# Routing weights of a mixture-of-experts stage: broadcast rows read from device memory in place of a picking matmul

**Profile.** One profiled execution on the slowest core, in us unless ns is written; L12 is line 12 of the kernel. 1 busy time (PEld: TensorE's weight loads), 2 busy tenths in 40 slices (PEclk: granted clock), 3 DMA queues, 4 the chain that ended last, 5 costly groups with the idle time before them and its releaser, 6 DMA issues. The chain is left out here.

```text
span 2138.9 us, 65491 instructions
## 1 busy us (share of the span) xinstructions
PE 1901.4 (89%) x28518; PEld 1190.4 (56%) x28528; DVE 1400.1 (65%) x2413; ACT 1256.8 (59%) x1783; POOL 248.4 (12%) x279
## 2 busy tenths in 40 slices
PE   8899999999998586999699999999999997757888
PEld 5577777777755453333356566565666655445333
DVE  3677777777636655555578888887887884455444
ACT  3477777777733552222278778777777876355222
POOL 4000000000031511111001001001001100041000
PEclk8999999999999687999799999999999999869999
DMA  4455545544300200111644544554554450120110
GB/s 141 107 134 131 130 132 132 140 123 126 74 3 10 52 4 23 40 36 30 131 84 84 94 84 92 93 89 94 88 93 94 84 77 8 15 49 3 39 30 30
DMA packets 63929, 161.63 MB, mean 76 GB/s; under 512 B 21796, under 2 KB 26020, under 8 KB 63268
## 3 DMA queue, kind: packets, MB, share of 16 engines
q1 hardware_dynamic: 61828, 154.33, 33.7%
q10 hardware_dynamic: 1824, 3.20, 0.7%
HBM read 68.13 MB, written 1.05 MB: 32 GB/s over the span
## 5 line engine op out<-in xcount | busy, mean ns | idle before, releaser
L603 ACT ACTIVATE Pb<-ps 128x1024 f32<-128x1024 f32 (+2 forms) x640 | 634.2, 1002 | 206.6 <-PE ps L552 158.4
L675 DVE TENSOR_REDUCE MX<-ps 128x2 f32<-128x804 f32 (+1 forms) x386 | 368.8, 986 | 59.9 <-PE ps L519 58.7
L572 PE MATMUL ps<-Pb,V 128*17 128x64 f32 (+1 forms) x13312 | 360.0, 248 | 9.0 <-issue 4.1
L677 DVE TENSOR_REDUCE MX<-ps 128x1 f32<-128x402 f32 (+1 forms) x512 | 278.0, 571 | 101.4 <-PE ps L523 91.6
L572 PEld LDWEIGHTS ps<-Pb,V 128*17 128x17 f32 (+1 forms) x13312 | 256.3, 97 | 96.0 <-issue 63.4
L519 PE MATMUL ps<-KST,QW 50*128 50x402 bf16 (+1 forms) x1024 | 176.6, 340 | 24.0 <-ACT V L622 17.2
L552 PE MATMUL ps<-QW,KST 50*128 50x128 bf16 (+1 forms) x3328 | 165.5, 219 | 30.0 <-ACT Pb L603 29.4
L503 PE MATMUL ps<-W,CT 128*128 128x128 f32 (+1 forms) x1144 | 168.1, 286 | 1.1 <-ACT V L622 1.1
L552 PEld LDWEIGHTS ps<-QW,KST 50*128 50x128 bf16 (+1 forms) x3328 | 101.0, 96 | 113.2 <-ACT Pb L603 84.0
L495 PE MATMUL ps<-CT,W 128*128 128x402 f32 (+1 forms) x352 | 146.6, 541 | 18.5 <-DMA CT<-ctxT 12.0
L523 PE MATMUL ps<-KST,QW 96*128 96x402 bf16 (+1 forms) x512 | 154.1, 339 | 4.8 <-issue 2.2
(11 more groups left out here) (232 smaller groups left out, 2697.8 us busy)
## 6 DMA issues: line engine op xcount, KB each, us to landing
CT<-ctxT SPq DMA_DIRECT2D x44, 800.5 KB, 5.0
KST<-HL SPq DMA_DIRECT2D x320, 100.1 KB, 3.0
KST<-C SPq DMA_DIRECT2D x320, 100.1 KB, 3.0
ABO<-ctxT SPq DMA_DIRECT2D x10, 800.5 KB, 5.5
T<-ctxT SPq DMA_DIRECT2D x10, 800.5 KB, 4.4
KST<-HL SPq DMA_DIRECT2D x128, 50.0 KB, 2.7
KST<-C SPq DMA_DIRECT2D x128, 50.0 KB, 2.7
CT<-experts SPq DMA_DIRECT2D x32, 192.0 KB, 2.3
```

Source lines behind the costliest of these rows:

```text
L572: mm = nc.tensor.matmul(ps[32 * quad:32 * quad + m, SUM, oc:oc + nh * S], V[0:n, b % 2, tile, v0:v0 + m], Pb[0:n, buffer(b, x), ti * att.W ...
L603: nc.scalar.activation(Pb[0:n, buffer(b, x), 0:banks * 512].rearrange("p (a c) -> p a c", a=banks), score_banks(b, x)[0:n, 0:banks, :], AC ...
L675: nc.vector.reduce_max(MX[:, b % 2, 2 * j:2 * j + 2], work(job)[:, :, 0:n], AX.X).then_inc(freed["dve"], 1)
L677: nc.vector.reduce_max(MX[:, b % 2, j:j + 1], work(job)[:, 0:n], AX.X).then_inc(freed["dve"], 1)
```

**Timings so far.**

| | before |
|---|---|
| time, median of 3 runs | 2155.56 us (2146.95 to 2160.63) |
| the profiled execution's own time | 2140.7 us |
| its span | 2138.9 us |
| TensorE matmul busy | 1901.4 us (89%) |
| VectorE busy | 1400.1 us (65%) |
| ScalarE busy | 1256.8 us (59%) |
| granted clock from 834 to 1012 us, where the 64 units run | 0.99 to 1.00 |
| TensorE busy in those 178 us | 176.3 us |
| VectorE busy in them | 90.6 us |
| DMA share in them | 0.11 to 0.13 |

**Computes.**

```python
scores = sigmoid(xf @ gate_weight.T)                     # 2048 tokens x 32 experts
...                                                      # 4 of 8 groups, then the top 6 experts
tw = jnp.take_along_axis(scores, topk_idx, axis=1)
tw = tw / (tw.sum(-1, keepdims=True) + 1e-20) * 2.5
combine = zeros((T, 32)).at[arange(T)[:, None], topk_idx].add(tw)
for gu, dn, c in experts:                                # all 32, every token
    routed += c[:, None] * ((silu(xf @ gu[:64].T) * (xf @ gu[64:].T)) @ dn.T)
out = routed + (silu(xf @ shared_gate_w.T) * (xf @ shared_up_w.T)) @ shared_down_w.T
```

**Patch.** The routing weights are turned by fp32 matmuls against the identity into four PSUM banks, copied to SBUF as 32 rows, and stored once to a tensor in device memory. For each item two DMAs read a row of 1024 weights each and write it to 64 partitions; there are two such buffers. VectorE's second product takes them from SBUF. The matmul that picked the weights, its tables and their loads are gone, and the queue of SyncE now issues, in order, the weights of an item and then the experts of the item two later.

```diff
 def bass_perceiver_kernel(nc, xT, ctxT, wpack, bpack, experts, picks, trees, outT):
+    ROUTED = nc.dram_tensor("routed", (E, N), F32, kind="Internal").ap()
...
-            CBS = area(NT * E).bitcast(BF16).rearrange("p (t e) -> p t e", t=NT)
-            CTT = HL[0:2 * E, 0, :]
+            BYE = C[0:E, :]
+            RW = Pb[:, 2:4, :]
...
+            turned_banks = (6, 7, 0, 1)
...
-                link(nc.vector.tensor_scalar(TW, TW, ROUTE_SCALE, None, ALU.mult))
-                link(nc.vector.tensor_copy(CBS[:, :, 0:E], TW))
-                nc.vector.tensor_tensor(CBS[:, :, E:2 * E], TW, CBS[:, :, 0:E], ALU.subtract).then_inc(s["parts"], 1)
+                nc.vector.tensor_scalar(TW, TW, ROUTE_SCALE, None, ALU.mult).then_inc(s["parts"], 1)
...
-                eng.wait_ge(s["turned"], 1)
-                for i in range(2):
-                    nc.scalar.activation(CTT[:, i * 1024:(i + 1) * 1024], ps[0:2 * E, 6 + i, :].bitcast(BF16), ACT.Copy
-                                         ).then_inc(s["weights"], 1)
+                for i, bank in enumerate(turned_banks):
+                    eng.wait_ge(s["turned"], i + 1)
+                    nc.scalar.activation(ck(BYE, i), ps[0:E, bank, :], ACT.Copy).then_inc(s["weights"], 1)
...
+            spreads = [sem(f"moe_weights{i}") for i in range(2)]
+            stored = sem("moe_weights_stored")
...
-                    eng.wait_ge(s["weights"], 2)
...
-                            nc.tensor.matmul(ps[:, 2 + 2 * k + cc, :], WP[:, slot, a, k * D:(k + 1) * D],
-                                             ck(XP[:, b, :], 2 * sweep + cc), start=(i == 0), stop=(i == 2))
-                    mm = nc.tensor.matmul(ps[:, 6 + cc, :], HL[0:2 * E, 1, slot * 128:(slot + 1) * 128],
-                                          ck(CTT, 2 * sweep + cc), start=True, stop=True)
+                            mm = nc.tensor.matmul(ps[:, 2 + 2 * k + cc, :], WP[:, slot, a, k * D:(k + 1) * D],
+                                                  ck(XP[:, b, :], 2 * sweep + cc), start=(i == 0), stop=(i == 2))
...
+                if slot is None and not sweep:
+                    eng.wait_ge(s["weights"], NC)
...
-            def dve_item(sweep, item, shared=False):
...
                         ins.then_inc(s["mid"], 1)
+                        if cc == 0:
+                            eng.wait_ge(spreads[buffer], (sweep * (NI - 1) + item - 1 - buffer) * 16 + 32)
                         eng.wait_ge(s["mid"], unit(sweep, item, cc) + 1 - 2 * (sweep + 1))
-                        ins = nc.vector.tensor_tensor(h, h, ps[:, 6 + cc, :], ALU.mult)
+                        ins = nc.vector.tensor_tensor(h, h, RW[:, buffer, cc * CH:(cc + 1) * CH], ALU.mult)
                     ins.then_inc(s["hid"], 1)
...
-            def sp_item(sweep, item, slot):
-                if not isinstance(item, int):
-                    eng.wait_ge(s["down"], unit(sweep, item, 0) - 2 * SLOTS + 2)
-                elif sweep:
-                    eng.wait_ge(s["down"], unit(sweep, item, 0) - 2 * SLOTS)
+            def sp_experts(sweep, item):
+                slot = (item - 1) % SLOTS
+                if sweep or item > SLOTS:
+                    eng.wait_ge(s["down"], unit(sweep, item, 0) - 2 * SLOTS + (2 if item > SLOTS else 0))
                 eng.dma_start(CT[:, slot // 2, slot % 2 * 3 * D:(slot % 2 + 1) * 3 * D], experts[item - 1]
                               ).then_inc(loads[slot], 16)
-                eng.dma_start(HL[0:2 * E, 1, slot * 128:(slot + 1) * 128], picks[item - 1]).then_inc(loads[slot], 16)
+
+            def sp_weights(sweep, item):
+
+                buffer = (item - 1) % 2
+                if item > 2:
+                    eng.wait_ge(s["hid"], unit(sweep, item - 2, 1) + 1)
+                elif sweep:
+                    eng.wait_ge(s["hid"], unit(0, NI - 2 + item - 1, 1) + 1)
+                for k in range(2):
+                    e = 2 * (item - 1) + k
+                    eng.dma_start(RW[64 * k:64 * k + 64, buffer, :],
+                                  ROUTED[e:e + 1, sweep * 1024:(sweep + 1) * 1024].broadcast_to([64, 1024])
+                                  ).then_inc(spreads[buffer], 16)
...
-                        for t in range(NT):
-                            tr = nc.tensor.transpose(ps[0:2 * E, 6 + t // 8, :].bitcast(BF16)[:, t % 8 * 128:(t % 8 + 1) * 128],
-                                                     CBS[:, t, :], wb("ident16"))
-                        tr.then_inc(s["turned"], 1)
+                        for i, bank in enumerate(turned_banks):
+                            for t in range(4):
+                                tr = nc.tensor.matmul(ps[0:E, bank, t * 128:(t + 1) * 128], TW[:, 4 * i + t, :], w("ident"),
+                                                      start=True, stop=True)
+                            tr.then_inc(s["turned"], 1)
...
-                    for k in range(SLOTS):
-                        sp_item(sweep, k + 1, k)
-                    with eng.Fori(1, NI // SLOTS) as i:
-                        for k in range(SLOTS):
-                            sp_item(sweep, i * SLOTS + (k + 1), k)
+                    if not sweep:
+                        for item in range(1, SLOTS + 1):
+                            sp_experts(sweep, item)
+                        eng.wait_ge(s["weights"], NC)
+                        eng.dma_start(ROUTED, BYE).then_inc(stored, 16)
+                        eng.wait_ge(stored, 16)
+                    else:
+                        for item in range(1, SLOTS + 1):
+                            sp_experts(sweep, item)
+                    for item in range(1, NI):
+                        sp_weights(sweep, item)
+                        if item > 2 and item + 2 < NI:
+                            sp_experts(sweep, item + 2)
```

More of the change, by code:

```diff
@@ L1449, in up @@
                 if cc == 0 and slot is not None:
-                    eng.wait_ge(loads[slot], (sweep * (NI - 1) * 32 // SLOTS) + ((item - 1 - slot) * (32 // SLOTS)) + 32)
+                    eng.wait_ge(loads[slot], (sweep * (NI - 1) * 16 // SLOTS) + ((item - 1 - slot) * (16 // SLOTS)) + 16)
                 if sweep or not (isinstance(item, int) and item == 0):
@@ L1506, in act_item, with dve_item @@
                                          ).then_inc(s["gate"], 1)
-            def dve_item(sweep, item, shared=False):
+            def dve_item(sweep, item, shared=False, buffer=None):
                 for cc in range(2):
@@ L1570, in moe_stage @@
                     with eng.Fori(0, NI // 2) as i:
-                        dve_item(sweep, i * 2 + 1)
-                        dve_item(sweep, i * 2 + 2)
+                        dve_item(sweep, i * 2 + 1, buffer=0)
+                        dve_item(sweep, i * 2 + 2, buffer=1)
                     for cc in range(2):
@@ L1588, in tree_stage @@
             loads = [sem(f"moe_load{i}") for i in range(SLOTS)]
-            loads_before = 2 * (E // 2) // SLOTS * 32
+            loads_before = 2 * (E // 2) // SLOTS * 16
             WOFF = (0, INNER, NODES, NODES + D, NODES + 2 * D)
```

**After the run.** The edit saved 1.5% of the run time.

The kernel after takes 2114.65 us (median of 4 runs, 2111.31 to 2121.61) against 2152.77 us for the kernel before (4 runs, 2146.95 to 2160.63). The medians lie 38.1 us apart. The ratio recorded for the two sets of runs is 0.985 with a 95% interval of 0.9814 to 0.9886, that is 32 us less, by the interval 25 to 40. The forecast was 2137.5 us with 2125 to 2153, so the gain was about twice the 18 us of the sum.

A forecast was written before the change was run, and what follows sets the result against it. The prediction took TensorE to bound the expert stage's 64 units: -20.5 us for the removed pick plus 2.5 us at the start gave -18 us from 2155.6, so 2137.5 us, with 2125 to 2153 us 8 times in 10.

The forecast's parts named there:

- the 18 us of the sum: Whole kernel: -20.5 us from the units plus 2.5 us at the start, 0.8% of 2155.6 us.
- TensorE sets the pace of the units: Expert stage: nothing waits between TensorE's matmuls, one unit lasts 2.67 us, and TensorE stays the limit after the change.
- a unit would fall by 0.32 us, to 2.35: Expert stage: the pick holds TensorE 0.32 us per unit; without it a unit should last 2.35 us, not 2.67.
- the term of 20.5 us: Expert stage: 64 units each give back the pick's 0.32 us, 20.5 us in all.
- the start would cost 2.5 us: Stage start: slower fp32 turning, partly overlapped, less dropped conversions and copies, makes the first silu 2.5 us later.
- an estimate of 7: Stage start: turning the weights in fp32, at about four passes, grows from 1.91 us to about 7 us.
- VectorE stays off the limit: Loop of two units: VectorE's two products are done 4.0 us after the unit began, under 4.7 us for two units.
- the broadcast reads would land in about 3 to 4 us: Expert stage: later reads are issued about 6 us ahead of use and land in about 3 to 4.
- The 3 us that might have shown at the first read: Stage start: store and first two broadcast reads end about when VectorE wants them; up to 3 us may show.
- The strongest way to slower: Expert stage: reads and expert load pass serially, 7.7 us per item, adding 76 us, 2232 us; slower by over 1%: 0.10.

**Why the prediction was wrong.**

The main cause of the gain is that the matmul which picked the routing weights used 64 rows of the array between matmuls that use 128. It cost its own pass of 512 columns, 0.2155 us, and another 0.30 us in equal parts at itself and at the matmuls on both sides: 0.515 us in each of the 64 units (one pair of experts on 512 tokens), 33 us in all. Padding it with zero rows to 128 in the kernel before brought the unit from 2.67 to 2.37 us and the kernel from 2153.0 to 2134.7 us. Put back into the new kernel with nobody reading it, on 64 rows it brought the unit back to 2.67 us and the kernel to 2151.7 us; on 128 rows the unit took 2.37 us and the kernel 2138.9. That the rows are the cause is shown by these runs; what in the array makes the change of rows cost time is not.

- That TensorE sets the pace of the units was right. In each of the two kernels TensorE, once its first unit had begun, waited 1.4 us in all for another engine up to the end of the stage, and the unit fell by what the pick had cost TensorE.
- That a unit would fall by 0.32 us, to 2.35, was wrong, and this is the step that failed. 0.32 us was the distance from the pick's start to the next matmul's. The prediction took the down projection's 0.96 us and the six bf16 matmuls' 1.39 us as their own cost. After the change they take 0.86 and 1.29 us. The unit fell by 0.515 us to 2.155, so the term of 20.5 us should have been 33.0. With it the sum would have given 2125.1 us, the lower end of the range; the median of 2114.65 us lies another 10.5 us below.
- The trace of before held a sign of it. The unit before was 2.67 us for eleven passes of 512 columns, six bf16, one for the pick and four in fp32. A group of four bf16 matmuls lasts 1.03 us there and one of six 1.46, so one pass is 0.215 us. Eleven passes at 0.2155 us are 2.37 us, so 0.30 us per unit was no work at all. The pick's weight load started with the pick itself, at the same 942.62 us; padded to 128 rows it starts 0.21 us ahead.
- The Trainium skill says in "TensorEngine Tiling (Array Packing)", section Key Properties: "Changing tiling mode (not just tile) drains the TensorE". The traces agree as far as they go: two changes per unit, from 128 rows to 64 and back, cost 0.30 us together, and none is paid when the matmul has 128 rows. The draining itself is not seen in them.
- That the start would cost 2.5 us was near, in part by luck. The first unit begins 1.7 us later and the first two units take 0.3 us longer; the kernel without pick, store and reads has a stage 2.8 us shorter than the new one. The fp32 turning took 6.56 us against an estimate of 7. The clock was left out of the prediction: the first two units ran at 0.56 granted, about 7 us, while before it was 0.52 for 4 us and then 1.00. That cost some 1.3 us, estimated from these rows, and the pick's absence from the same two units gave 1.0 us back.
- That VectorE stays off the limit was right: its second product ends 3.84 us after its unit begins, inside the 4.31 us that two units last. The estimate was 4.0 us, against 4.7.
- That the broadcast reads would land in about 3 to 4 us was right in the median, 3.9 us, and short at the tail, 5.2 us. They cost the units nothing, but with the second read issued about 5.2 us ahead of its use the margin was thin. The 3 us that might have shown at the first read did not show. The strongest way to slower, reads that pass one after another and set the pace at 7.7 us per item, did not happen: an item takes 4.31 us with 154 GB/s and a DMA share of 0.54.
- The medians differ by 38.1 us and the ratio of 0.985 (0.9814 to 0.9886) stands for 25 to 40 us; the stage accounts for 30.0 (179.3 us from the router's first matmul to the last addition, against 209.3). The profiled executions of six kernels took between 1930 and 1954 us outside the stage (span less stage), where the programs are the same, so what lies beyond 30 us can't be put down to the change. In the kernel without pick, store and reads TensorE stood idle for 13.1 us in front of the score matmuls of the first cross attention with no wait in the profile to show for it, against 2.2 before and 7.2 after; the cause is open.

**What to carry to other kernels.**

When an engine is full, don't price an instruction by the distance to the next one alone: count the passes of the whole loop, multiply by the measured length of one, and ask what the remainder is. A matmul on fewer rows than its neighbours can pay at both of its sides, here 0.30 us each time, and padding its operands with zero rows to the shape of the neighbours can take that back without moving any work: here the padding alone took 17.9 us off the stage, where the whole change took 30.0. Putting matmuls of one shape together, so that the rows change less often, should do the same; no run here tried it.

**What the runs showed of the hardware.**

- A bf16 matmul of 512 columns on 64 rows between matmuls on 128 rows cost 0.515 us, and the same on 128 rows 0.215 us. The difference lies in equal parts of 0.1 us at the pick, at the fp32 matmul behind it and at the bf16 matmuls ahead of it.
- The weight load itself does not get longer on 64 rows: it takes 93 ns, against 98 ns on 128. The Trainium skill says in "TensorE: Matmul & The Clock Gate", section LDWEIGHTS (loading the stationary operand), that its time goes by columns and not by rows; the trace agrees on the load. What went with the rows here is when the load started: together with its matmul on 64 rows, 0.21 us ahead of it on 128.
- Reading one row of 4 KB of device memory into 64 partitions, two such reads per 4.31 us beside the experts' loads, ran at 154 GB/s in all and landed in 3.9 us. By the profile's count each row was read from device memory 64 times, once per partition: the execution read 84.39 MB in place of 68.13.
